# Attention stage: another order of ScalarE's work, the remainder split one step on, query and key bias added by a matmul

**Trace summary.** How to read it: one execution, slowest core, us unless ns; L and a number is a source line. 1 busy time by engine, 2 the same in 40 slices (tenths; PEclk the granted TensorE clock), 3 DMA queues, 4 the chain that set the end, 5 groups by cost and what they waited for, 6 DMA issues and landing times.

```text
span 371.8 us, 8020 instructions
## 1 busy us (share of the span) xinstructions
PE 271.3 (73%) x2529; PEld 227.7 (61%) x2529; DVE 256.9 (69%) x688; ACT 192.5 (52%) x395; POOL 259.1 (70%) x215
## 2 busy tenths in 40 slices
PE   0457697767899899898640011599999999999991
PEld 0334466646677677677420000489999898999991
DVE  3997556996888888889748777664757747474530
ACT  0566435235776776777634000256847557475650
POOL 6996359697888888885305960333989898988753
PEclk9988699996999999999975555569999989899998
DMA  8990000530010010010108130103272746825222
GB/s 246 373 381 15 1 1 2 209 132 0 30 56 28 28 56 28 28 56 30 59 29 254 56 113 0 31 28 143 25 259 30 255 104 196 251 45 197 30 28 28
DMA packets 24917, 35.91 MB, mean 97 GB/s; under 512 B 2112, under 2 KB 19520, under 8 KB 24768
## 3 DMA queue, kind: packets, MB, share of 16 engines
q1 hardware_dynamic: 21824, 31.45, 24.5%
q0 software_dynamic: 3072, 4.20, 6.6%
HBM read 29.35 MB, written 6.29 MB: 96 GB/s over the span
## 4 chain that ended last, share of the span: by engine, by line
PE 38%; DVE 26%; ACT 12%; issue 11%; POOL 6%; DMA 3%; DVEq 1%; ACTq 1%; SPq 0%; POOLq 0%
PE bank L1556 12%; PE bank L1548 9%; ACT Ebd L735 7%; PE bank L1503 4%; PE bank L1322 4%; DVE CTX L1144 3%; DVE X L1048 2%; DVE X L1052 2%; POOL X L552 2%; DMA X<-in_x 2%; ACT XA L701 2%; ACT X L726 2%; PE bank L1330 1%; DVE RES L925 1%; PE bank L1313 1%
## 5 line engine op out<-in xcount | busy, mean ns | idle before, releaser
L735 ACT ACTIVATE Ebd<-X 32x512 f32<-32x512 f32 x64 | 40.2, 628 | 9.4 <-DVE X L1052 8.8
L597 POOL TENSOR_TENSOR W2l<-V,W2h 128x1024 fp32r<-128x1024 f32 x16 | 42.1, 2632 | 1.0 <-ACT W2h L790 1.0
L627 POOL DMA_INDIRECT out<-CTX,IDX x16 | 32.9, 2053 | 13.3 <-DVE CTX L1270 11.2
L1548 PE MATMUL bank<-XETf,CTX 128*128 128x256 f32 x128 | 39.2, 389 | 0.0
L1556 PE MATMUL bank<-W2h,rounded 128*128 128x256 f32 x128 | 38.4, 300 | 0.4 <-POOL W2l L597 0.3
L1548 PE MATMUL bank<-rounded,W1h 128*128 128x256 f32 x128 | 38.3, 381 | 0.0
L552 POOL TENSOR_TENSOR X<-X,cf 128x1024 f32<-128x1024 f32 x16 | 38.1, 2383 | 0.0
L1556 PE MATMUL bank<-W2l,rounded 128*128 128x256 f32 x128 | 37.4, 292 | 0.0
L1556 PE MATMUL bank<-W2h,HMl 128*128 128x256 f32 x128 | 37.3, 292 | 0.0
L1256 DVE TENSOR_TENSOR HMl<-bank,rounded 128x512 fp32r<-128x512 f32 x32 | 21.9, 690 | 16.1 <-ACT rounded L801 15.6
L1396 PE MATMUL bank<-rounded,XTh 128*128 128x512 f32 (+1 forms) x128 | 31.1, 367 | 1.6 <-DVE X L1023 1.6
(11 more groups left out here) (211 smaller groups left out, 810.3 us busy)
## 6 DMA issues: line engine op xcount, KB each, us to landing
CTX<-in_w SPq DMA_DIRECT2D x16, 512.0 KB, 6.5
V<-in_w SPq DMA_DIRECT2D x8, 1024.0 KB, 5.4
CTX<-in_ctx SPq DMA_DIRECT2D x4, 1024.0 KB, 11.7
X<-in_x SPq DMA_DIRECT2D x4, 512.0 KB, 7.3
out<-RES SPq DMA_DIRECT2D x16, 128.0 KB, 1.7
x<-RES SPq DMA_DIRECT2D x16, 128.0 KB, 1.8
CTX<-in_b SPq DMA_DIRECT2D x1, 1024.0 KB, 8.9
V<-in_w_qkv SPq DMA_DIRECT2D x1, 768.0 KB, 13.1
```

Of the source, the lines that this page charges most:

```text
L597: nc.gpsimd.tensor_tensor(W2l[:, f, :], W2[:, j, f, :], W2h[:, f, :].bitcast(F32), ALU.subtract).then_inc(w2l_ready, 1)
L627: nc.gpsimd.indirect_dma_start(out[:, :], bass.IndirectOffsetOnAxis(ap=IDX[:, e, h:h + 1], axis=0), Y[:, j, h, :], None, compute_op=ALU.ad ...
L735: last = nc.scalar.activation(Ebd[own, :, b, :], ST[own, :, :], ACT.Copy)
L1548: last = nc.tensor.matmul(bank[f // 2][:, (f % 2) * CAP:(f % 2 + 1) * CAP], w[:, f * P:(f + 1) * P], x, start=k == 0, stop=k == len(passes ...
```

**Starting point.**

- median of three runs: 372.57 us (372.11 to 374.15)
- profiled execution: its own time: 373.67 us
- profiled execution: span: 371.8 us
- mean granted TensorE clock: 0.88
- busy: TensorE, VectorE, ScalarE, GpSimd: 271.3, 256.9, 192.5, 259.1 us
- chain that ended last, by engine: PE 38%, DVE 26%, ACT 12%, issue 11%, POOL 6%
- attention steps in the trace: from about 70 to about 194 us

**Task.**

```python
xn = x * rsqrt(mean(x * x, -1) + EPS) * norm_w
q = (xn @ Wq.T + bq)        # 16 heads of 16 features
k = (xn @ Wk.T + bk)
v = (xn @ Wv.T + bv)
scores = einsum('bhqd,bhkd->bhqk', q, k) * hd ** -0.5      # causal mask
attn = softmax(scores, axis=-1)
out = einsum('bhqk,bhkd->bhqd', attn, v) @ Wo.T + bo
return xn + out
```

**Modification.** ScalarE's order within a step becomes copies of the weights (tile n-2), exponentials (n-1), XTh (n+1), XA (n+2). VectorE computes XTl of tile n at the start of step n, behind the sums, where it had computed XTl of tile n+1 at the end of step n. The bias of queries and keys is no longer added by VectorE: one more matmul of 512 columns, its two halves prepared once on GpSimd, opens each accumulation in bank 2, and the block transpose reads bank 2.

```diff
@@ GpSimd, once, before the attention steps
+            nc.gpsimd.memset(one_row[:, :], 0.0).then_inc(bias_step, 1)
+            pool.wait_ge(bias_step, 1)
+            for r in range(2):
+                nc.gpsimd.memset(one_row[r * S:r * S + 1, :], 1.0).then_inc(bias_step, 1)
+            pool.wait_ge(bias_step, 3)
+            nc.gpsimd.tensor_copy(bias_from[:, :], one_row[:, :]).then_inc(bias_ready, 1)
+            nc.gpsimd.tensor_copy(bias_qk[:, :], row("bqk")[0:2 * S, :]).then_inc(bias_step, 1)
+            pool.wait_ge(bias_step, 4)
+            nc.gpsimd.tensor_tensor(bias_qk[S:2 * S, :], row("bqk")[S:2 * S, :], bias_qk[S:2 * S, :].bitcast(F32), ALU.subtract).then_inc(bias_ready, 1)
+            pool.wait_ge(bias_ready, 2)
             pool.wait_ge(bo_ready, 1)
             residual(0)
@@ ScalarE, step(n)
                     weights(n - 2)
+                if live(n - 1):
+                    exps(n - 1)
                 if live(n + 1):
                     turned(n + 1)
                 if live(n + 2):
                     normed(n + 2)
-                if live(n - 1):
-                    exps(n - 1)
@@ VectorE, queries(t)
                 if later(t, 1):
-                    dve.wait_ge(qkt_ready, t)
+                    dve.wait_ge(qbd_ready, t)
                 dve.wait_ge(qkv_done, t + 1)
-                nc.vector.tensor_tensor(QK[:, :], bank[2][:, :], row("bqk"), ALU.add).then_inc(qk_ready, 1)
-                if later(t, 1):
-                    dve.wait_ge(qbd_ready, t)
-                dve.wait_ge(qk_ready, t + 1)
-                nc.vector.transpose(QKT[:, :, :, :].rearrange("p a b c -> p (a b c)"), QK[:, :]).then_inc(qkt_ready, 1)
+                nc.vector.transpose(QKT[:, :, :, :].rearrange("p a b c -> p (a b c)"), bank[2][:, :]).then_inc(qkt_ready, 1)
@@ VectorE, step(n)
                     sums(n - 2)
+                if live(n) and later(n, 1):
+                    turned_rest(n)
                 if live(n - 4):
...
                     x2(n - 3)
-                if live(n + 1):
-                    turned_rest(n + 1)
                 if isinstance(n, int) and n == 0:
@@ TensorE, qkv(t)
+                if later(t, 1):
+                    pe.wait_ge(qkt_ready, t)
+                else:
+                    pe.wait_ge(bias_ready, 2)
+                nc.tensor.matmul(bank[2][:, :], bias_from[:, :], bias_qk[:, :], start=True, stop=False)
                 pe.wait_ge(xt_ready, t + 1)
                 if later(t, 1):
-                    pe.wait_ge(qk_ready, t)
                     pe.wait_ge(v_ready, t)
...
-                        last = nc.tensor.matmul(to, x[:, c, :], w[:, c, part], start=k == 0, stop=k == len(passes) - 1)
+                        last = nc.tensor.matmul(to, x[:, c, :], w[:, c, part], start=k == 0 and part.start > 0, stop=k == len(passes) - 1)
```

More of the change, by code:

```diff
@@ L188, in perceiver @@
         bv_all = sb("bv_all", [P, DC, P])
+        bias_qk = sb("bias_qk", [2 * S, 2 * D], F32R)
+        bias_from = sb("bias_from", [2 * S, P], F32R)
+        one_row = sb("one_row", [2 * S, P])
         AT = sb("AT", [P, DC, P])
@@ L301, in perceiver @@
         qkv_done = sem("qkv_done")
-        qk_ready = sem("qk_ready")
         qkt_ready = sem("qkt_ready")
@@ L307, in perceiver @@
         bv_ready = sem("bv_ready")
+        bias_step = sem("bias_step")
+        bias_ready = sem("bias_ready")
         bo_ready = sem("bo_ready")
```

**Forecast.** No engine is full; a loop of waits through ScalarE and VectorE sets 6.94 us a step, a TensorE loop close behind. Steady steps -1.7, last steps -0.2, start +1.4 sum to -0.5: 372.1 us, range 369.6 to 374.0.

**Outcome.** The kernel needs nearly the same time, 0.39% more.

The changed kernel takes 374.32 us (median of 19 runs, 372.55 to 376.07) against 373.12 us for the kernel before in the same comparison (19 runs). The ratio is 1.0039, 95% interval 1.0021 to 1.0058: slower by about 1.5 us (1.2 us between the two medians). The profiled execution took 373.79 us, its span is 372.0 us.

What follows compares the result with a forecast made beforehand.

Steps and rivals of the forecast that it cites:

- The start costs 1.4 us: First attention steps: XTl of tile 1 behind the norms delays later work, an estimated 1.4 us left at the first Ebd copies.
- The loop through ScalarE's XTh and XA sets the pace, and without them would run in 6.4 us: Steady steps: copies, XTh, XA, exponentials, sums, division, transpose take 6.94 us; removing XTh and XA leaves about 6.4.
- The loop through TensorE runs in 6.59 us plus 0.26 to 0.30 for the bias matmul: Steady steps: copies, values matmuls, qkv, copy of V could run in 6.59 us; the bias matmul adds 0.26 to 0.30.
- About 6.8 us a step, 0.1 to 0.15 less, 1.7 us over 13 steps: Steady attention steps: about 6.8 us each, 0.1 to 0.15 less than before, some 1.7 us gained over 13 steps.
- Taking the addition off VectorE shows little: VectorE's bias addition is on neither loop of waits; removing it gains perhaps 0.2 us in the last steps.
- GpSimd's preparation fits ahead of the first matmuls: At the start, GpSimd's bias preparation should fit ahead of the first matmuls; no separate cost was given.
- The way to slower: longer stalls keep TensorE at its low clock and the steady steps gain nothing, 374.8 us: Start stalls keep TensorE's clock low one step longer, steady steps gain nothing: 374.8 us; chance of slower 0.12.

**Why the prediction missed.**

**The main cause.** The change slows the first steps of the attention. The remainder of tile 1 (XTl) is now computed behind the second half of the norms on VectorE, and TensorE waits 2.20 us for it; XTh of tile 2 is now behind the first exponentials, another 2.03 us. With steps 0 and 1 both in the old order and all else changed, the kernel took 372.42 us, a ratio of 0.9982 to the kernel before (0.9960 to 1.0005), where the whole change has 1.0039 (1.0021 to 1.0058): the new order of the first steps costs 0.6%, about 2.1 us, and everything else in the change gives back only 0.7. With the remainder of tile 1 alone put back ahead of the norms, the kernel took 370.11 us, ratio 0.9909 (0.9877 to 0.9941): 1.3%, or 4.9 us, below the whole change hang on that one instruction's place.

The prediction was 372.1 us, a gain of 0.5, with a range of 369.6 to 374.0. Measured were 374.32 us, a loss of about 1.5. Two terms of its sum failed. The start was put at 1.4 us and cost 2.1; all the rest was put at 1.9 us of gain (1.7 in the steady steps, 0.2 in the last ones) and brought 0.7, with an interval that reaches from a gain of 1.5 to a loss of 0.2. By these figures the second miss, 1.2 us, is larger than the first, 0.7, though the intervals do not part them. Step by step:

- *The start costs 1.4 us.* The mechanism was named rightly, the size is the term that failed. The copies of the weights into the block-diagonal tile (Ebd) started 4.63 us later than before the first time and 2.37 the second time; about 1.1 us of the first figure, and up to as much of the second, come from a low clock in this execution ahead of the waits, which two kernels with the same work up to there did not have. The 1.4 us had no working and no term for the clock: behind the waits TensorE was granted 0.53 and 0.60 of full speed, and the rest of tile 1's products took 2.27 us where they take 1.22 at full clock (74.70 to 76.97 after, 73.00 to 74.22 with the remainder of tile 1 ahead of the norms). The Trainium skill, "TensorE: Matmul & The Clock Gate", Part 1, says that the array's clock is gated by how busy the engine has been; the low stretches behind the waits agree, while with the remainder of tile 1 ahead of the norms waits of 2.02 and 2.08 us left the clock at 1.00.
- *The loop through ScalarE's XTh and XA sets the pace, and without them would run in 6.4 us.* The first half holds for the kernel before. The second was not reached: with the new order alone the step stayed at 6.94 us, since VectorE's own list (6.30 us of work in 6.94) and its round trip to ScalarE's exponentials bound next. That loop was missing from the prediction.
- *The loop through TensorE runs in 6.59 us plus 0.26 to 0.30 for the bias matmul.* The mechanism was right. Measured, it is 6.48 plus 0.43, together 6.91 us. The matmul was priced like one of four in a row (0.26 to 0.30 us), but from its start to the next matmul it took 0.43. Issued instead in TensorE's wait for the Ebd copies, it left the loop, the step fell to 6.6 us and the kernel took 370.98 us, ratio 0.9939.
- *About 6.8 us a step, 0.1 to 0.15 less, 1.7 us over 13 steps.* This failed. Its own terms add up to 6.85 to 6.89, which is 0.05 to 0.09 us less a step and 0.7 to 1.2 us over 13 steps. Against these terms the matmul took 0.13 to 0.17 us more and the rest of the loop 0.11 less. It came to 0.03 us less a step, 0.3 us over the ten steps between the second and the twelfth Ebd copies.
- *Taking the addition off VectorE shows little.* True of the kernel before as it stood: with the bias part alone the step went from 6.94 to 6.91 us and the ratio was 0.9983 (0.9959 to 1.0006). Yet the new order does worse without it: with the new order and the addition kept on VectorE the kernel took 376.04 us, ratio 1.0092 (1.0059 to 1.0125). The 0.2 us expected of the last steps did not come; they took 0.45 us more.
- *GpSimd's preparation fits ahead of the first matmuls.* It did: it ended at 65.56 us, and the first bias matmul started at 66.61, right behind other matmuls. With the bias part alone the first Ebd copies came 0.41 us earlier than before.
- *The way to slower: longer stalls keep TensorE at its low clock and the steady steps gain nothing, 374.8 us.* The time is close to what was measured (374.32), and the steady steps did gain almost nothing. The part on the clock is not borne out: behind its waits TensorE spent 6.6 us at a low clock in the whole change and 6.4 in the kernel before, only earlier, so the time came out near in part by luck.

**What to carry to other kernels.**

When the order of a software pipeline is changed, trace its first steps by hand as well as a steady one: work that moves "one step on" can land behind a one-off block (here 3.4 us of norms). Exempting one instruction of one step, two lines of code, turned a loss of 0.4% into a gain of 0.9%. Write down every loop of waits before pricing a cut, each engine's own list included: here three of them, each binding in another version of the kernel, ran in 6.91 to 6.94 us. A matmul added to a loop is priced from its start to the next one's (here 0.43 us), and here it cost least where TensorE waited anyhow. Compare traces from a common mark, and look at the granted clock ahead of the place that was changed: one execution can carry a low stretch that is not the change's doing.

**What the runs showed of the hardware.**

- TensorE slows behind some waits and not behind others of like length. In the kernel before, a wait of 2.72 us was followed by 6.4 us at a granted clock of 0.54; in the whole change the clock was 0.53 behind a wait of 2.20 us. With the remainder of tile 1 ahead of the norms, waits of 2.02 and 2.08 us left it at 1.00. In the whole change it also fell to 0.50 with TensorE busy throughout (66 to 68 us), where six of the eight traces have 1.00 in the same work. What decides was not tried.
- The same division on VectorE (128x512, both inputs in SBUF) took 0.69 us with the bias part alone (GpSimd's addition beside it then 1.23 us instead of 1.06), 0.76 before, 0.99 in the whole change and 1.19 with the new order alone, by where GpSimd's products lay beside it. The Trainium skill, "GPSIMD Engine Reference", section Specifications, names contention over SBUF between GpSimd and VectorE's instructions with two SBUF inputs; the rows agree, though no run took GpSimd's work away.
- The block transpose (128x512) took 0.67 to 0.72 us from PSUM and 0.71 from SBUF: reading the bank directly cost nothing.
